# Two gated cross-attention layers with routed experts: indirect stores spread over the steps, and rank matmuls moved to the front of a step

## The edit

`scatter` takes a list of which of its four stores to issue. For all routings but the first and the last ones of a stage, the four stores are no longer issued behind `route`: each is issued in a step of its own of the next iteration, once that step's scores have been computed (in layer 1 the fourth comes behind the mask conversion of step 3). In both layers the C unit is put first in step 7 instead of last.

```diff
-    def scatter(self, pool, rows_in):
-
-        for k, s in [(k, s) for k in range(2) for s in range(2)]:
+    def scatter(self, pool, rows_in, some=(0, 1, 2, 3)):
+
+        for k, s in ((m // 2, m % 2) for m in some):
             pool.indirect_dma_start(out=rows_in[:, :], in_=self.rows[0:S, s * D:(s + 1) * D], in_offset=None,
...
     for k, kind in enumerate("NGC"):
-        at[Z_AT + 2 + k].append((kind, 0, 0, -1))
+        at[Z_AT + 2 + k].insert(0 if kind == "C" else len(at[Z_AT + 2 + k]), (kind, 0, 0, -1))
...
                     split_context(0, i + 2, unit_done.at(i, 0))
+                if i > 1:
+                    for p in range(3 if sched is full else 4):
+                        pool.wait_ge(scored.sem, scored.at(i, 2 * p + 1))
+                        router.scatter(pool, D_["xs1"], (p,))
+                if sched is full:
                     convert(0, i + 2, maxed.at(i, H))
+                if sched is full and i > 1:
+                    router.scatter(pool, D_["xs1"], (3,))
...
                 router.route(pool, i + part)
-                router.scatter(pool, D_["xs1"])
+                if sched is final:
+                    router.scatter(pool, D_["xs1"])
...
     if last:
-        at[half + QUAD_VALUE + 1] += [("W", 0, 0, 0), ("C", 0, 0, -1)]
+        at[half + QUAD_VALUE + 1] += [("C", 0, 0, -1), ("W", 0, 0, 0)]
...
-    at[7] += [("K", 0, 1, 0), ("Q", 0, 1, 0), ("V", 0, 2, 0), ("C", 0, 0, -1)]
+    at[7] += [("C", 0, 0, -1), ("K", 0, 1, 0), ("Q", 0, 1, 0), ("V", 0, 2, 0)]
...
+                    if i > 1 and p < half:
+                        pool.wait_ge(scored.sem, scored.at(i, p + 1))
+                        router.scatter(pool, D_["xs0"], (p,))
+                    if i == PAIRS - 1 and p == QUADS + QUAD_VALUE:
+                        router.scatter(pool, D_["xs0"])
...
                             router.route(pool, i + unit[3])
-                            router.scatter(pool, D_["xs0"])
+                            if unit[3] == 0:
+                                router.scatter(pool, D_["xs0"])
```

## What the kernel has to compute

```python
x = x + tanh(g_xattn[0]) * L0_xattn(layernorm(x), ctx, ctx, mask)      # 16 heads of 16
x = x + tanh(g_ffn[0])   * L0_ffn(layernorm(x))                        # top 2 of 8, capacity 500
x = x + tanh(g_xattn[1]) * L1_xattn(layernorm(x), ctx, ctx, mask)      # 16 heads of 64, then a layer norm
x = x + tanh(g_ffn[1])   * L1_ffn(layernorm(x))                        # top 2 of 8

# routing, in both expert blocks
logits = xt @ w_g
top_v, top_i = lax.top_k(logits, 2)
exp_rank = cumsum(one_hot(top_i)) - 1        # place of a row within its expert's region
```

## The kernel as it stood

| | before |
|---|---|
| median of 3 runs | 1640.41 us (1635.63 to 1641.55) |
| profiled execution, its own time | 1649.22 us |
| its span | 1647.5 us |
| TensorE busy | 1334.5 us, 81% |
| VectorE busy | 883.2 us, 54% |
| ScalarE busy | 800.8 us, 49% |
| GpSimd busy | 408.7 us, 25% |
| attention stage of layer 0 | about 140 to 430 us of the span |
| attention stage of layer 1 | about 735 to 1435 us of the span |

### Its profile

The page is one execution under the profiler, slowest core; times in us unless marked ns, Lnnn a source line. Parts: engine busy times, 40 slices in busy tenths (PEclk is TensorE's granted clock), DMA queues, the critical chain, the costliest instruction groups (busy, mean ns, idle before and its releaser), DMA issues. The chain is left out here.

```text
span 1647.5 us, 36347 instructions
## 1 busy us (share of the span) xinstructions
PE 1334.5 (81%) x10688; PEld 1063.1 (65%) x10689; DVE 883.2 (54%) x2927; ACT 800.8 (49%) x2195; POOL 408.7 (25%) x711
## 2 busy tenths in 40 slices
PE   2799999998199997159999999999998999459970
PEld 2567666665188887057777777777787876336650
DVE  3466666675254553546675666666566667222223
ACT  3577777776154552236464555545464545123320
POOL 1335555453300001711010212121212111300016
PEclk9899999999599999569999999999899999679995
DMA  5922222210233420220000000000000014211213
GB/s 125 413 86 73 70 83 83 83 49 17 80 130 137 153 102 30 76 81 11 11 12 11 21 11 21 10 21 10 22 10 21 1 36 173 96 40 64 64 57 107
DMA packets 47373, 111.35 MB, mean 68 GB/s; under 512 B 10828, under 2 KB 31500, under 8 KB 43468
## 3 DMA queue, kind: packets, MB, share of 16 engines
q1 hardware_dynamic: 37188, 96.25, 16.6%
q0 software_dynamic: 8192, 13.15, 2.8%
q10 hardware_dynamic: 1872, 0.68, 0.3%
HBM read 70.37 MB, written 43.84 MB: 69 GB/s over the span
## 5 line engine op out<-in xcount | busy, mean ns | idle before, releaser
L759 ACT ACTIVATE b_prob<-b_prob,b_low 100x361 f32<-100x361 f32 x256 | 154.9, 605 | 122.3 <-DVE b_low L871 122.3
L608 PE MATMUL b_ps_p<-b_context_part,b_wk_part 128*128 128x362 f32 x768 | 163.5, 351 | 0.0
L767 ACT COPY b_prob_t<-b_ps_t 128x300 f32<-128x300 f32 x256 | 103.6, 405 | 122.0 <-PE b_ps_t L672 119.3
L1413 ACT ACTIVATE a_prob<-a_prob,a_low 100x361 f32<-100x361 f32 x256 | 153.2, 600 | 7.1 <-DVE a_low L1547 7.1
L672 PE MATMUL b_ps_t<-ident,b_prob 100*128 100x100 f32 x768 | 121.6, 269 | 37.1 <-ACT b_prob_t L767 36.4
L614 PE MATMUL b_ps_p<-b_wv_part,b_context_part 128*128 128x512 f32 (+1 forms) x576 | 151.6, 405 | 0.0
L871 DVE CUSTOM_DVE_ANT_0 b_prob<-b_ps_s,b_mask_bias 100x361 f32<-100x361 f32 x256 | 121.3, 531 | 40.3 <-PE b_ps_s L662 22.6
L1547 DVE CUSTOM_DVE_ANT_0 a_prob<-a_ps_s,a_mask_bias 100x361 f32<-100x361 f32 x256 | 121.4, 531 | 38.5 <-PE a_ps_s L1314 38.5
L1421 ACT COPY a_prob_t<-a_ps_t 128x300 f32<-128x300 f32 x256 | 97.6, 407 | 84.1 <-PE a_ps_t L1324 81.9
L672 PEld LDWEIGHTS b_ps_t<-ident,b_prob 100*128 100x128 f32 x768 | 81.8, 146 | 81.6 <-issue 67.5
L608 PEld LDWEIGHTS b_ps_p<-b_context_part,b_wk_part 128*128 128x128 f32 x768 | 129.5, 196 | 0.3 <-issue 0.3
(11 more groups left out here) (295 smaller groups left out, 2651.0 us busy)
## 6 DMA issues: line engine op xcount, KB each, us to landing
rows_in<-zero SPq DMA_DIRECT2D x44, 512.0 KB, 4.9
w<-in_c_fc SPq DMA_DIRECT2D x8, 1024.0 KB, 6.2
w<-in_c_proj SPq DMA_DIRECT2D x8, 1024.0 KB, 4.8
a_context<-in_ctx SPq DMA_DIRECT2D x16, 361.0 KB, 3.6
b_context<-in_ctx SPq DMA_DIRECT2D x16, 361.0 KB
rows_in<-rows_in SPq DMA_DIRECT2D x8, 512.0 KB, 4.0
f_xe<-rows_in SPq DMA_DIRECT2D x8, 512.0 KB, 3.2
rows_out<-f_ye SPq DMA_DIRECT2D x8, 512.0 KB, 2.6
```

Source lines behind the costliest of these rows:

```text
L608: ins = nc.tensor.matmul(bank[:, 0:LN2], w_parts["k"][a][:, k, t * P:(t + 1) * P], cx_parts[s][b][:, k, :], start=m == 0, stop=m == DK * l ...
L759: nc.scalar.activation(prob[0:S, k, 0:L], prob[0:S, k, 0:L], ACT.Exp, bias=low[0:S, k:k + 1], scale=-1.0, accum_out=total[0:S, k:k + 1]).t ...
L1413: nc.scalar.activation(prob[0:S, k, 0:L], prob[0:S, k, 0:L], ACT.Exp, bias=low[0:S, k:k + 1], scale=-1.0, accum_out=total[0:S, r:r + 1]).t ...
```

## Expected

The prediction took TensorE, nearly always busy in the second attention, as the bound, with two waits per iteration to move. Terms of +1.25 and -1.22 us cancel, 1 to 3 us may be added: 1642 us, no change, range 1631 to 1652.

## Timing with the edit

About level: a run takes 0.44% more time than it did.

| | before | after |
|---|---|---|
| median | 1639.58 us (27 runs, 1628.74 to 1646.21) | 1645.99 us (27 runs, 1632.22 to 1654.64) |
| ratio after / before | | 1.0044, 95% interval 1.0026 to 1.0061 |
| profiled execution's span | 1647.5 us | 1645.5 us |
| TensorE busy | 1334.5 us | 1341.0 us |
| mean time of an iteration, layer 0 (6 of them) | 44.35 us | 46.78 us |

The kernel became slower by about 7 us. The two profiled executions end 2 us apart and do not show that: the one of before took 1649.2 us by its own time, nearly 10 above its kernel's median. But inside them the stages moved in opposite ways. The last two rows of the table are worked out from the times at which TensorE turns the routed rows (line 225), once per iteration: six intervals from 124.55 to 390.64 us before and from 122.69 to 403.35 us after, and five from 874.26 to 1310.26 and from 880.14 to 1307.51 us.

The account below looks back on a forecast made before the run.

Parts of the forecast that it names:

- the band of 0.5%: Whole kernel: time within 0.5% of before, chance 0.5; faster by over 0.5% had 0.22, slower 0.28.
- The last edge and the first attention: Second attention's loop exit and the whole first attention stage: together they may add 1 to 3 us.
- The same store in layer 1: Second attention: fourth store delays the layer norm's scales by some 2 us, about what ScalarE's other work covers.
- VectorE's gap at the loop's edge: Second attention, loop edge: VectorE's 3.40 us before the next scores, read as its jump back.
- GpSimd in its way: Rival at the loop edge: GpSimd causes the 3.4 us; six edges give back about 2.5 us each, time 1633 us.
- The two terms that cancel: Second attention: step 7 loses about 1.25 us, the edge gains 1.22 us; +0.03 us on each of five jumps.
- The clock, left open: TensorE's clock, 1.2 of 2.4 GHz after step 7's wait: longer wait there can deepen it, shorter edge wait spare it.

## Review

### Why the prediction held, and which step of it was off

- **The main cause.** The change makes the kernel slower by 0.44% (1.0026 to 1.0061) because in the first layer the last of the four indirect stores is issued in step 3, just ahead of the next layer norm's scales, which must wait until the stores have landed, since the rows they lead to overwrite what the stores read. There the store meets the loads of the next context: the landing took 4.45 us after the store's end (1.7 for the store before it, issued in a quiet stretch), the scales began at 212.71 instead of 209.09 us, and TensorE waited 1.83 us for the rows; GpSimd's wait for the landing alone was 1.58 us. Two runs take this cause away: with the stores of that layer in a row again the kernel took 1635.3 us (0.9987 of before), and with only the fourth store moved one step earlier 1632.2 us (0.9980). One has it alone: that layer's spread stores put into the kernel before gave 1652.8 us (1.0089). In the traces an iteration of that layer took 45.4 to 46.8 us in the four kernels with the late store and 43.7 to 44.4 us in the four without it; over six iterations 11.8 us between the means. That the loads make the landing long is read from the trace; no run moved them.
- **The forecast time.** 1642 us, no change, with a range from 1631 to 1652 us: the measured 1646 us lies in it, and its 0.44% within the band of 0.5% that was given the chance of 0.5. Yet it is a loss clear of the noise and not "no change", and that it is so small is in part luck. The late store, which the prediction did not price, costs 9 to 15 us by these runs (1.0044 against 0.9987 and 0.9980 with it taken out, 1.0089 with it alone); the rest of the change seems to give some of that back. Without the late store the kernel was 2 to 3 us faster than before, within the noise (up to 1.0007 and 1.0005), and what gives it back was not taken apart.
- **The step that was off.** "The last edge and the first attention may add 1 to 3 us." The first attention added about 12 us in the traces. The prediction looked at what spreading the stores shortens; that the fourth delays the next scales it saw, put the delay at some 2 us and left it to ScalarE's other work to cover, with rows of the second layer only. It did not ask who waits for the *landing*. The row was there: before the change the scales of layer 0 had once waited 1.8 us for exactly these stores, and that GpSimd waits for the count of landed stores stands in the code in front of the scales (`pool.wait_ge(self.dispatched, 64 * j)`).
- **The same store in layer 1** was said to cost nothing, since ScalarE has other work. That held: after the change neither GpSimd has a wait for a landing nor ScalarE one for these scales among their waits in the loop of that stage. The fourth store landed there in 2.7 to 2.8 us from the start of its issue, and a step takes about 11 us, one of layer 0 about 5.5, so the same order leaves twice the time.
- **VectorE's gap at the loop's edge.** The prediction read it as VectorE's jump back and not as GpSimd in its way. That held in the main: where VectorE leaves the loop the gap was 0.63 us before the change, with GpSimd ranking beside it, and at 995.14 us VectorE began before the ranking ended (995.28). With the ranking moved away from the edge the gap was still 2.61 to 2.95 us, against 3.14 to 3.40 before. Where the half microsecond went is open; GpSimd works there after the change too, on the context of the next pair (996.24 to 998.80). The Trainium skill, in "Runtime: NRT & Kernel Launch", section "Instruction fetch mechanics", says that a taken branch to a target outside the two pages held must fetch that page before execution goes on; the trace agrees, as far as it shows a gap at jumps back and none where the loop ends.
- **The two terms that cancel.** With the rank matmuls first, a keys unit moves out of TensorE's idle time in step 7 (1.25 us lost), and VectorE jumps back sooner (1.22 us won). As a sum this held: the iterations without the long stretches at the lower clock took 85.5 to 85.7 us before, and those after the change 85.3 to 85.4 with one of 86.0. By itself neither term was measured.
- **The clock, left open.** The prediction said that a shorter wait at the edge can spare it. In the trace it did: TensorE's wait at the edge fell from 2.5 us or more to 1.4 or less, and the 7 and 10 microseconds at 1.2 GHz that stood behind two of the five edges before are gone; the iterations with them took 89.7 and 89.5 us. Two further edges of before had 3.4 us at that level. In the 14 us behind an edge the clock fell at 10 of 15 edges in the three kernels with the rank matmuls last, and at 1 of 25 in the five with them first. Over all traces an iteration of the second layer took 86.5 to 87.2 us with the rank matmuls last (three kernels) and 85.5 to 86.2 us with them first (five). Yet with the rank matmuls of layer 1 moved alone, the time was 0.9999 of before (0.9978 to 1.0020), where the 1.2 us between the means of the two groups, in each of five iterations, would be 0.36%. One profiled execution per kernel is a thin base, and that of before took 1649.2 us, nearly 10 above its kernel's median. What this part of the change is worth stays open; it is not what decides the sign.
- **How a wait of about 1.5 us per iteration becomes 12 us.** Between the traces of the changed kernel and of before the six iterations differ by 14.6 us. Of these about 4.5 us are TensorE's waits for the rows (5.5 against 1.0, without the long one at the stage's end). Summed over the stretch from 160 to 400 us, in slices of 3 us, one minus the granted clock comes to 20.5 us after and 8.6 us before; these 12 us of missing clock are about the rest, some of them falling into the waits. With the spread stores of layer 0 alone the missing clock was 8.5 us, as before, and the waits were 8.2 instead of 1.0 us. So the split between wait and clock differs from kernel to kernel; only the cause in front of both is the same. The waits and the clock were not varied by themselves, so the split is read, not shown.

### What to carry to other kernels

A store that only has to be out of the way sooner or later still has a reader: whoever overwrites its source waits for its landing. Before stores are spread over an iteration, find that wait and count back from it the landing, as it is where the store will fall (here 4.5 us behind the issue beside other transfers, 1.7 in a quiet stretch), and one step in reserve; here moving one of four stores one step earlier made the whole loss good. And a matmul that moves into an idle stretch pushes the next unit out of it, so count both.

### What the runs showed of the hardware

The indirect store of 100 rows of 1 KB landed 4.45 us after GpSimd had issued it, in a stretch in which the DMA engines were busy: 1.03 of their capacity by the count, 391 GB/s, with the loads of the next context and the clearing of 512 KB blocks. The one before it, in the stretch of the first row, with 51 GB/s, landed 1.7 us after its issue.

```profile
200.00:204.00 4.00, 3.77 (x52) 2.60 (x51) 2.54 (x11) 2.80 (x10) 1.33 (x2) 1.00 0.19 51
205.00:208.00 3.00, 3.00 (x28) 2.10 (x27) 1.26 (x3) 2.10 (x8) 1.56 (x2) 1.00 0.43 110
208.00:211.00 3.00, 1.69 (x34) 1.16 (x32) 2.81 (x14) 2.05 (x6) 2.73 (x3) 1.00 1.03 391
```

The Trainium skill, in "DMA: Bandwidth & Descriptors", section "Latency and other measured facts", puts most of a transfer's fixed cost of some 2 us down to the round trip to memory, which grows under load. By that figure alone, as an estimate, the landing would have been about half as long; the quiet stores agree with it, and the longer landing under load fits what it says. The load differs here only between places in a trace, where after the change the stores in the quiet stretches of layer 0 took 2.7 to 3.1 us from the start of their issue and the five in the busy one 5.3 to 5.4.

VectorE's jump back in the hardware loop of layer 1 stands in the traces as a gap of 2.6 to 3.4 us, at each of 40 jumps in eight kernels.
